# A decoder layer on eight cores: five engine queues in a new order

### What does this kernel compute?

```python
# 1: selective scan (d_inner 256, 16 states, rank 64, chunks of 32 steps)
xc, res = jnp.split(x @ W_in.T + b_in, 2, axis=-1)
u = silu(causal_depthwise_conv(xc, conv_w) + conv_b)
dlt, Bm, Cm = jnp.split(u @ W_x.T, [64, 80], axis=-1)
delta = softplus(dlt @ W_dt.T + b_dt)
A = -jnp.exp(A_log)
dA = jnp.exp(einsum('bld,dn->bldn', delta, A))
dBu = einsum('bld,bln,bld->bldn', delta, Bm, u)
carry = dA * carry + dBu; y = einsum('bkdn,bkn->bkd', carry, Cm)   # state 0 at each chunk
x = layernorm(x + (y * silu(res)) @ W_out.T + b_out)
# 2: causal attention over ctx, 16 heads of 8
x = layernorm(x + softmax(mask(q @ k.T * 8 ** -0.5)) @ v @ Wo.T)
# 3: feed-forward, 512 wide, values rounded to 1/256, GELU piecewise linear in 32 pieces
x = layernorm(x + round(gelu_pwl(round(x @ w1 + b1)) @ w2 + b2))
```

### Which lines change?

Only the lists of steps change, plus the number of zero products; no function is edited.

- TensorE: `step_rank(0)` goes ahead of `step_bias(0)`; `keys_values` goes ahead of `b_first`; mask products, transposes and value products of the attention part change places with their neighbours; zero products are 17, 3, 2 and 9 in place of 18, 4, 2 and 5.
- ScalarE: `copy_values` and the decays of unit (0, 0) go between the softplus steps of the two batches; `copy_keys` goes behind the decays of unit (0, 4); two GELU calls of batch 1 swap.
- GpSimd: the inputs of units (0, 2) to (0, 4) go ahead of batch 1's `step`.
- VectorE: `third_tap(1, 1)` goes ahead of `copy_rank(0)`, the zeroing of the decay banks and the negation of A go earlier, `softplus_base(0)` goes ahead of `z_abs(1)`, and some steps of attention and the feed-forward part swap.

```diff
--- before.py
+++ after.py
@@ -547,26 +547,26 @@
             conv_inputs(1, 0)
             conv_inputs(1, 1)
             gate_inputs()
+            step_rank(0)
             step_bias(0)
-            step_rank(0)
             step_inputs(0)
             step_rank(1)
             rows_b_c()
             step_bias(1)
             step_inputs(1)
+            keys_values()
             b_first()
-            keys_values()
             c_first(0)
-            fill_states(18)
+            fill_states(17)
             c_first(1)
             state_sum(0, 0)
+            scores_mask(0, 0)
+            residual(0)
             c_first(2)
-            residual(0)
             state_sum(0, 1)
-            fill_sums(4)
+            fill_sums(3)
             c_first(3)
             state_sum(0, 2)
-            scores_mask(0, 0)
             state_sum(0, 3)
             c_second(0)
             project_out(0)
@@ -580,18 +580,18 @@
             c_second(2)
             state_sum(1, 1)
             c_second(3)
+            state_sum(1, 2)
             probs_transposed(0, 0)
-            state_sum(1, 2)
             state_sum_block(1, NG - 1, 0, range(GS), 1, False)
+            scores_mask(0, 2)
             state_sum_block(1, NG - 1, 1, range(GS // 2), 0, False)
             state_sum_block(1, NG - 1, 1, range(GS // 2, GS), 1, True)
-            scores_mask(0, 2)
             probs_transposed(0, 1)
             residual(1)
             project_out(1)
             scores(0, 2)
+            weigh_values(0, 0)
             scores_mask(0, 3)
-            weigh_values(0, 0)
             weigh_values(0, 1)
             x1_transposed(1)
             scores(0, 3)
@@ -604,40 +604,40 @@
             probs_transposed(0, 3)
             weigh_values(0, 2)
             probs_transposed(1, 0)
+            weigh_values(0, 3)
             attention_residual(0)
-            weigh_values(0, 3)
+            scores_mask(1, 2)
             probs_transposed(1, 1)
-            scores_mask(1, 2)
             scores(1, 2)
+            context_transposed(0)
             scores_mask(1, 3)
-            context_transposed(0)
             scores(1, 3)
             attention_out(0)
             weigh_values(1, 0)
             probs_transposed(1, 2)
             weigh_values(1, 1)
             probs_transposed(1, 3)
+            weigh_values(1, 2)
             x2_transposed(0)
-            weigh_values(1, 2)
             weigh_values(1, 3)
             hidden_bias(0, 0)
             hidden(0, 0)
             context_transposed(1)
+            hidden_bias(0, 1)
             attention_residual(1)
-            hidden_bias(0, 1)
             attention_out(1)
             hidden(0, 1)
-            hidden_bias(1, 1)
             hidden_bias(1, 0)
             down_bias(0)
+            hidden_bias(1, 1)
             fill_tail(2)
             x2_transposed(1)
             hidden(1, 0)
             hidden(1, 1)
+            down_bias(1)
             down(0, 0)
             down(0, 1)
-            down_bias(1)
-            fill_tail(5)
+            fill_tail(9)
             down(1, 0)
             down(1, 1)

@@ -768,15 +768,15 @@
             softplus_exp(0)
             a_exponent()
             softplus_ln(0)
+            copy_values()
             softplus_exp(1)
+            decays(0, 0)
             softplus_ln(1)
-            copy_values()
-            decays(0, 0)
             decays(0, 1)
             decays(0, 2)
             decays(0, 3)
+            decays(0, 4)
             copy_keys()
-            decays(0, 4)
             decays(0, 5)
             decays(0, 6)
             decays(0, 7)
@@ -817,8 +817,8 @@
             copy_x2T(1)
             hidden_rounded(1, 0)
             hidden_rounded(1, 1)
+            gelu_knots(1, 0)
             gelu_next_knots(1, 0)
-            gelu_knots(1, 0)
             gelu_knots(1, 1)
             gelu_next_knots(1, 1)

@@ -919,16 +919,16 @@
             one_plus_e(1)
             softplus_error(1)
             softplus_base(1)
-            step(1)
             scan_input(0, 2)
             scan_input(0, 3)
             scan_input(0, 4)
+            step(1)
+            round_mask()
             scan_input(0, 5)
+            times_u(1)
             scan_input(0, 6)
-            times_u(1)
             scan_input(0, 7)
             scan_input(1, 0)
-            round_mask()
             scan_input(1, 1)
             scan_input(1, 2)
             scan_input(1, 3)
@@ -1169,27 +1169,27 @@
             pads(1)
             convolution_bias()
             second_tap(0, 0)
+            third_tap(0, 0)
             second_tap(0, 1)
-            third_tap(0, 0)
+            zero_chunks(0)
             third_tap(0, 1)
+            zero_chunks(1)
             second_tap(1, 0)
             second_tap(1, 1)
             third_tap(1, 0)
-            zero_chunks(0)
+            third_tap(1, 1)
             copy_rank(0)
-            third_tap(1, 1)
             z_max(0)
             z_abs(0)
             copy_rank(1)
+            zero_chunks(2)
             copy_rows()
-            zero_chunks(1)
             one_plus_e(0)
+            negate_a()
             softplus_error(0)
             z_max(1)
-            negate_a()
-            zero_chunks(2)
+            softplus_base(0)
             z_abs(1)
-            softplus_base(0)
             step(0, 0)
             step(0, 1)
             times_u(0, 0)
@@ -1244,8 +1244,8 @@
             row_max(1, 1)
             copy_probT(1, 0)
             row_sums(0)
+            context_scaled(0)
             copy_probT(1, 1)
-            context_scaled(0)
             row_max(1, 2)
             row_max(1, 3)
             stats2(0)
@@ -1266,10 +1266,10 @@
             rise(0, 0)
             norm2(1)
             interpolate(0, 0)
+            slope(0, 1)
             fraction(0, 1)
-            slope(0, 1)
+            gelu_rounded(0, 0)
             rise(0, 1)
-            gelu_rounded(0, 0)
             interpolate(0, 1)
             knots(1, 0)
             gelu_rounded(0, 1)
```

### What did one profiled run look like?

How to read it: one execution, slowest core, us unless ns; L and a number is a source line. 1 busy time by engine, 2 the same in 40 slices (tenths; PEclk the granted TensorE clock), 3 DMA queues, 4 the chain that set the end, 5 groups by cost and what they waited for, 6 DMA issues and landing times.

```text
span 79.6 us, 1348 instructions; the slowest of 8 cores (78.6 to 79.6 us)
## 1 busy us (share of the span) xinstructions
PE 68.3 (86%) x417; PEld 52.3 (66%) x417; DVE 58.8 (74%) x141; ACT 47.1 (59%) x142; POOL 37.0 (46%) x52
## 2 busy tenths in 40 slices
PE   5996799994979998696999999999999999896600
PEld 2384699641959867374579988749859999482500
DVE  0058279999999999899999636243668529999980
ACT  4346693999977494905996133489349727583000
POOL 7994017789999996679992002000002002100050
PEclk9999999999999999999999999999999999999997
DMA  0854006671759950007000000000000000000002
GB/s 13 210 111 157 0 8 67 175 297 37 16 59 315 399 169 14 12 17 259 4 0 0 0 8 0 0 0 0 0 0 8 0 0 0 0 0 0 4 0 66
DMA packets 3449, 4.83 MB, mean 61 GB/s; under 512 B 625, under 2 KB 1649, under 8 KB 3442
## 3 DMA queue, kind: packets, MB, share of 16 engines
q1 hardware_dynamic: 3298, 4.72, 22.7%
q10 hardware_dynamic: 144, 0.02, 0.2%
HBM read 4.45 MB, written 0.16 MB: 58 GB/s over the span
## 4 chain that ended last, share of the span: by engine, by line
PE 38%; DVE 15%; POOL 2%; issue 2%; ACT 1%; POOLq 1%
PE YA L410 7%; PE SC L470 5%; PE DK L470 4%; PE DK L484 4%; PE M L484 4%; DVE state L1047 3%; PE SC L476 2%; PE DK L476 2%; PE YA L419 2%; DVE inputs L1138 2%; DVE inputs L1123 2%; POOL state L899 2%; DVE inputs L1131 2%; DVE inputs L1117 1%; DVE inputs L1145 1%
## 5 line engine op out<-in xcount | busy, mean ns | idle before, releaser
L706 ACT ACTIVATE DK<-delta,A_sb 128x124 f32<-128x124 f32 x64 | 19.0, 352 | 3.2 <-DVE state L1047 3.1
L1047 DVE TENSOR_TENSOR_SCAN state<-DK,inputs 128x512 f32<-128x512 f32 x16 | 18.8, 1203 | 0.0
L903 POOL TENSOR_TENSOR rstd<-vareps,minus_half 128x1 f32<-128x1 f32 x6 | 3.5, 576 | 32.8 <-DVE vareps L1070 32.6
L865 POOL TENSOR_TENSOR inputs<-du,spread 128x512 f32<-128x512 f32 x14 | 17.5, 1278 | 0.0
L410 PE MATMUL YA<-state,consts 128*128 128x256 f32 x56 | 13.5, 383 | 0.6 <-POOL state L899 0.3
L410 PEld LDWEIGHTS YA<-state,consts 128*128 128x128 f32 x56 | 10.1, 190 | 2.3 <-DVE state L1055 0.7
L1055 DVE TENSOR_TENSOR state<-state,CB 128x512 f32<-128x512 f32 (+1 forms) x14 | 8.4, 630 | 0.0
L721 ACT ACTIVATE prob<-SC,nmax 128x128 f32<-128x128 f32 x16 | 4.5, 367 | 2.7 <-DVE nmax L1086 2.7
L378 PE MATMUL CB<-dlt,consts 128*128 128x128 f32 x32 | 4.4, 281 | 1.7 <-DVE state L1055 1.7
L378 PEld LDWEIGHTS CB<-dlt,consts 128*128 128x128 f32 x32 | 3.9, 190 | 2.6 <-DVE state L1055 2.6
L721 ACT ACTIVATE prob<-DK,nmax 128x128 f32<-128x128 f32 x16 | 4.6, 378 | 0.3 <-DVE nmax L1086 0.2
(11 more groups left out here) (210 smaller groups left out, 143.1 us busy)
## 6 DMA issues: line engine op xcount, KB each, us to landing
spread<-b_rows_dram SPq DMA_DIRECT2D x7, 256.0 KB, 6.3
c_rows<-b_rows_dram SPq DMA_DIRECT2D x3, 256.0 KB, 8.2
ffn<-in_ffn SPq DMA_DIRECT2D x1, 512.0 KB, 3.7
third<-in_third SPq DMA_DIRECT2D x1, 320.0 KB, 6.7
first<-in_first SPq DMA_DIRECT2D x1, 256.0 KB, 3.1
context<-in_context SPq DMA_DIRECT2D x1, 256.0 KB, 4.3
kbd<-kT SPq DMA_DIRECT2D x16, 8.0 KB
Wx<-in_wx SPq DMA_DIRECT2D x1, 128.0 KB, 3.1
```

What stands on the lines that cost most here:

```text
L706: last = fn(chunked(o[:, m * L:(m + 1) * L])[:, :, 1:], src, ACT.Exp, scale=A_sb[:, db, n:n + 1])
L865: tt(inputs[b][k][:], du[b][:, db, :].unsqueeze(1).to_broadcast([P, GS, L]), spread[b][g][:], ALU.mult)\
L1047: ve.tensor_tensor_scan(flat(state[b][:, g, db]), decay_bank(b, k)[:], flat(inputs[b][k][:]), 0.0, ALU.mult, ALU.add).then_inc(S["state_re ...
```

### How long did it take before?

| | |
|---|---|
| time, median of 3 runs | 80.98 us |
| the profiled execution's own time | 81.4 us |
| its span on the slowest core | 79.6 us (the others 78.6 to 78.9) |
| TensorE busy | 68.3 us (86%) x417 |
| VectorE busy | 58.8 us (74%) x141 |
| ScalarE busy | 47.1 us (59%) x142 |
| GpSimd busy | 37.0 us (46%) x52 |
| granted TensorE clock, slowest core | 0.994 of full speed |

### Did it help?

Run time went down by 1.2%.

The changed kernel takes 80.03 us (median of 4 runs, 79.86 to 80.04) against 81.00 us (4 runs, 80.94 to 81.15) for the kernel before: a ratio of 0.9879, 95% interval 0.9855 to 0.9903, or 0.97 us less. The forecast was 80.45 us in a range of 80.0 to 80.95 us, so the sign is right, the time lies at the low end of the range, and the gain is nearly twice the 0.5 us forecast. By the interval the gain is 0.8 to 1.2 us.

What follows compares the result with a forecast made beforehand. One chain was taken to bound the kernel: TensorE, VectorE and ScalarE up to the exponential, VectorE through the scans, TensorE, then VectorE in the feed-forward part. 80.98 - 0.44 - 0.07 = 80.47 us, called 80.45 us, range 80.0 to 80.95.

Steps and rivals of the forecast that it cites:

- Time won there reaches the end whole: Whole chain: time won before the first scan should be passed on through VectorE, TensorE and VectorE to the end.
- The head: Before batch 0's exponential: earlier rank product and last silu move its start from 11.38 to about 10.95 us.
- The stretch behind it: VectorE, exponential to first scan: loses only one small zeroing, under 0.1 us; first scan starts near 15.8 us.
- GpSimd, a rival: Follow-up's rival, no chance given: GpSimd beside VectorE, not the list, is the cause; stretch to delta stays near 1.72 us.
- ScalarE's new order: ScalarE, batch 1's logarithm between first two units' decays: may open waits, 0.3 us beyond the gain; slower has chance 0.12.
- The rest: Other moves mostly neutral: GpSimd's early inputs have slack; four more tail zero products sit in TensorE's idle time.
- Attention: TensorE's swaps leave its sum as it is; risk: reordered attention products open waits, 0.3 us beyond the gain.

### Why was the prediction right in its sign and short by half?

**What made the kernel faster.** Two things of like size, both ahead of the first scan. Time won there reaches the end whole (0.74 us at the first scan and at the first attention transpose, medians of the eight cores), since VectorE, then TensorE, then VectorE again run with hardly a gap behind it. First, the rank product of batch 0 went ahead of the bias product on TensorE, and VectorE's last convolution tap went ahead of the rank copy: with these two moves alone the kernel took 80.48 us, 0.5 us less than the kernel before. Second, VectorE's list between the exponential and delta, the step size of the scan, was put in a better order: with that list alone put back, the changed kernel took 80.45 us in place of 80.03 us, and its first scan stood 4.59 us behind the first softplus operation in place of 4.07 us. That reordering is the main cause of what the forecast missed. (VectorE makes delta as a softplus: `one_plus_e` adds one to the exponential and takes it off again, the softplus error is what that rounding lost, the base is the larger of z and 0 plus the error, delta is the base plus a logarithm, and du is delta times u.)

**The head, right.** I said the exponential would start 0.44 us earlier, because the rank product no longer stood 0.44 us behind the bias product and the table load no longer stood behind an idle 0.44 us on ScalarE. With the two moves alone it started 0.43 us earlier (10.47 to 10.04 us, medians of the eight cores). In the full change it was 0.34 us; there the rank copy started at 8.07 us against 7.93 us with the two moves alone, though the rank product started no later (7.23 and 7.29 us). That the other moves in VectorE's convolution list ahead of the copy did this is likely and not tested by itself.

**The stretch behind it, the step that failed.** I said that VectorE loses only one small zeroing, under 0.1 us, between the exponential and the first scan. It lost 0.39 us against the kernel before (4.46 to 4.07 us), and 0.52 us against the same kernel with the old list. I had counted operations removed from the stretch, and hardly any was; I had not counted what one that stays costs at another place:

- the negation of A took a turn of 0.21 us between two steps that didn't need it (0.12 us where GpSimd's operations beside it were left out). In front of the softplus error, which has to wait for the operation before it anyway, it cost 0.07 us (the error starts 0.40 us instead of 0.33 us behind `one_plus_e`);
- delta directly behind the base that it reads started 0.46 us after it. With batch 1's absolute value in between, each of these starts 0.33 us after the one before it: 0.13 us;
- the zeroing gave 0.05 us, the only one of the three that I had in the sum.

With 0.21 - 0.07 us for the negation these make 0.32 us. The rest of the 0.39 us is a balance of where GpSimd is met: 0.19 us less at the softplus error, 0.12 us more between delta and the first scan. With five small GpSimd operations left out of both orders the three make 0.27 us (0.12, 0.12 and 0.03 us), and the negation costs nothing in its new place.

The Trainium skill, page "VectorE: DVE Perf Modes", section "The DRAIN you can't avoid", found the same time for a row of VectorE copies with a semaphore after each and with one after the last alone, and says that the semaphore costs nothing extra there. In these rows every operation signals a semaphore, the ones 0.33 us apart too, so the signal is not what separates them; the wait on the neighbour's result is, at 0.46 us against 0.33 us from start to start.

**GpSimd, a rival that fell in part.** The softplus error was 0.60 us long in the kernel before and 0.41 us in the changed one, which looked like GpSimd out of the way. With the five small operations left out that GpSimd runs in this stretch, the first scan came 0.44 us sooner under the old list and 0.40 us under the new one, and the lists stayed 0.48 us apart. These operations take their 0.4 us in either order, from other operations of VectorE, so they don't make the difference. GpSimd is not out of it altogether: of the 0.48 us, 0.26 lie where nothing ran on GpSimd, and 0.2 at du, which under the old list came 0.17 us behind the start of GpSimd's next work, the softplus of batch 1, and under the new list ahead of it. No run left that work out. By the Trainium skill, page "SBUF — State Buffer", section "SBUF: two separate sides", a VectorE operation with two inputs in SBUF and a GpSimd operation that reads SBUF share a port pair: the one that starts first holds it for its whole length, and the other blocks fully. The trace agrees on who suffers: the error, which has two such inputs, grew to 0.61 us when it began 0.10 us after GpSimd's subtraction, and stayed at 0.41 us when it began 0.13 us before it, while GpSimd's grew from 0.43 to 0.57 us. It does not agree on a full block: with the old list and without the five operations, du ran from 12.88 to 13.57 us inside a GpSimd operation of 12.71 to 13.90 us, whose reader started at 13.98 us.

**ScalarE's new order, named as a risk and in truth needed.** I named batch 1's logarithm between the decays of the first two units as one of the ways to a slower kernel. With ScalarE's old list in the changed kernel the first decays started at 13.64 us instead of 12.88 us, the first scan waited for them by 0.17 us, and the kernel took 80.28 us in place of 80.03 us. VectorE's gain would not have come through whole without this move.

**The rest, right but for 0.1 us.** The scans take the same time from the first one to the first attention transpose (19.42 and 19.43 us). In the tail the nine zero products fill idle time: the wait of the last down products for VectorE fell from 0.93 to 0.29 us and the time from the first rounded half to the output is 11.77 and 11.78 us. Attention, held to be neutral, gave 0.11 us in the trace, where a wait of TensorE of 0.15 us for the first probabilities went; with its lists and those of the tail put back the kernel took 80.03 us, so the times don't resolve it.

**From 0.84 to 0.97 us.** The median core gained 0.84 us, the time 0.97 us, with an interval of 0.8 to 1.2 us, so the two need not differ. If they do, this may be why: the time is that of the slowest core, which lay about 0.5 us above the median core in the kernel before (spans of 79.2 and 78.7 us, medians over its executions) and 0.3 us in the changed one (78.2 and 77.9 us) and in the one with the head's two moves alone (78.7 and 78.4 us). In the kernel before, the rank product started 1.41 us behind the gate products on every core, so a late landing of the gate weights was passed on in full; in the changed kernel it is 0.97 to 1.35 us. That this is what narrows the spread is argued and not shown.

### What carries over to other kernels?

Where one engine runs a chain without a gap, price each operation by the distance from its start to the next start, at the place where it stands: a small independent operation costs a turn between two others and almost nothing between a result and its reader. When such a chain is shortened, look for the engine next in line (here ScalarE: in the kernel before, the first scan started 1.44 us behind the start of the first decays, and with ScalarE's old order in the changed kernel, where it had to wait for them, 1.26 us, so about 0.2 us were to spare) and move its work in the same change. And compare medians over all cores before subtracting two pages, as the slowest core may be slow for a reason of its own.

### What did the runs show of the hardware that was not expected?

- VectorE, 128 x 256 float32: a reader directly behind its writer starts 0.45 to 0.46 us after it, an independent operation 0.33 us. For the 0.29 us `one_plus_e` the two are 0.33 and 0.21 us.
- Five GpSimd operations of 128 x 128 and less, 1.8 us busy in all beside VectorE's old list and 2.3 us beside the new one, cost VectorE 0.40 to 0.44 us in either order of VectorE's list. An operation of 128 x 32 went from 0.17 to 0.27 us and a pair of 128 x 128 products from 0.49 to 0.71 us.
- A start 0.04 us after GpSimd's cast lengthened a VectorE operation with one SBUF input from 0.29 to 0.40 us; a start 0.01 us ahead of the cast left it at 0.29 us, and the cast took 0.44 instead of 0.29 us. A start 0.15 us after the cast, in the kernel before, left both at 0.29 us.
